# Both attentions of a decoder layer in one block, and the scatters of the expert stage two at a time

## The diff under test

The two attentions become functions that return their five programs, and one block runs first the one, then the other, with one barrier behind both. The parts of cross-attention's start that touch no memory of self-attention that is still used are called from inside self-attention: `first_loads` (weights, gains, context parts 0 and 1, batch 0 of `x1`) at step 123 on SP, `first_halves` at step 131 and `first_norm` at step 133 on VectorE. `finished` makes ScalarE and GpSimd wait for all of self-attention, its stores too; `psum_left` makes TensorE wait for the last addition. Some buffers change places in memory. In the expert stage the last batch's row scatters and the tiles' scatters each wait for the one two before. The semaphores of the scatters are made outside the attentions. In the diff, changes of indentation alone are left out.

```diff
+    LOADS_AT = STEPS * B - 5
+    HALVES_AT = STEPS * B + 3
+    NORM_AT = STEPS * B + 5
...
-        with nc.Block() as block:
-            @block.sync
-            def _(sp):
+        def run_sync(sp, first_loads):
...
+                if s == LOADS_AT:
+                    weights_used(sp)
+                    first_loads(sp)
...
+                if s == HALVES_AT:
+                    first_halves(dve)
+                if s == NORM_AT:
+                    first_norm(dve)
...
-        nc.all_engine_barrier(sems_to_clear=range(sems[0].num, sems[-1].num + 1))
+
+        def weights_used(eng):
+            eng.wait_ge(fill_psum, fill_at["k", B - 1, PAIRS - 1] + 1)
+
+        def finished(eng):
+            eng.wait_ge(fill_psum, len(what))
+            eng.wait_ge(fill_out, dve_out[-1])
+            eng.wait_ge(x1_out, 16 * B)
+            eng.wait_ge(filled, 16 * (STEPS * B + 1 + TILES * TOP_K))
+
+        def psum_left(eng):
+            eng.wait_ge(fill_out, dve_out[-1])
...
+        def first_loads(sp):
                 sp.dma_start(wkv_raw, wkv_t.rearrange("(c p) n -> p c n", p=P)).then_inc(wkv_in, 16)
-                load(0, 0)
-                load_x(xn, 0, x_norm_in)
+            load(sp, 0, 0)
+            load_x(sp, xn, 0, x_norm_in)
...
+        def run_sync(sp):
+            load(sp, 0, 2)
+            load(sp, 0, 3)
                 sp.wait_ge(wkv_ready, 1)
-                load_x(x_sb, 0, x_in)
+            load_x(sp, x_sb, 0, x_in)
...
+            psum_left(pe)
+            pe.wait_ge(const_ready, 2)
                 pe.wait_ge(wkv_ready, 1)
                 run(-1, False)
+            pe.wait_ge(const_ready, 3)
...
                 act.wait_ge(wkv_in, 16)
                 act.activation(wkv_hi[:], wkv_raw, ACT.Copy).then_inc(wkv_hi_done, 1)
                 for g in range(2):
                     act.wait_ge(ctx_in[g], 16)
                     act.activation(ct_hi[g][:], raw[g][:], ACT.Copy).then_inc(ct0_hi_done, 1)
+            finished(act)
...
+        def first_halves(dve):
+            dve.wait_ge(wkv_hi_done, 1)
+            dve.tensor_tensor(wkv_lo[:], wkv_raw, wkv_hi[:].bitcast(F32), ALU.subtract
+                              ).then_inc(wkv_ready, 1)
+            for g in range(2):
+                dve.wait_ge(ct0_hi_done, g + 1)
+                dve.tensor_tensor(ct_lo[g][:], raw[g][:], ct_hi[g][:].bitcast(F32),
+                                  ALU.subtract).then_inc(ct_ready, 1)
+
+        def first_norm(dve):
+            chain = Chain(dve, first_chain)
+            dve.wait_ge(x_norm_in, 16)
+            layernorm(dve, chain, xn, xn, TT, stats, mean_var, var[:], rstd[:], tmp[:]
+                      ).then_inc(xn_ready, 1)
...
+    IN_FLIGHT = 2
...
-                for t in range(TT):
-                    for k in range(TOP_K):
+                for n in range(TT * TOP_K):
+                    t, k = divmod(n, TOP_K)
+                    if n >= IN_FLIGHT:
+                        pool.wait_ge(sent[n % IN_FLIGHT], 16 * (n // IN_FLIGHT))
                         pool.indirect_dma_start(
                             out=rows, out_offset=bass.IndirectOffsetOnAxis(ap=place_i[:, t, k:k + 1], axis=0),
-                            in_=packed[:, t, :], in_offset=None).then_inc(sent, 16)
+                        in_=packed[:, t, :], in_offset=None).then_inc(sent[n % IN_FLIGHT], 16)
 
                 for t in range(N_TILES):
+                    if t >= IN_FLIGHT:
+                        before = t - IN_FLIGHT
+                        pool.wait_ge(y_sent[before % Y_RING], 16 * (before // Y_RING + 1))
                     pool.wait_ge(own_ready, t + 1)
                     pool.wait_ge(y_ready, t + 1)
...
+        with nc.Block() as block:
+            @block.sync
+            def _(sp):
+                own.sync(sp, first_loads)
+                cross.sync(sp)
...
+            @block.scalar
+            def _(act):
+                own.scalar(act)
+                cross.scalar(act)
+
+            @block.vector
+            def _(dve):
+                own.vector(dve, first_halves, first_norm)
+                cross.vector(dve)
+        nc.all_engine_barrier(sems_to_clear=range(first.num, last.num + 1))
```

More of the change, by code:

```diff
@@ L98, in layernorm, with self_attention @@
     return last
-def self_attention(nc, x, wq, wk, wv, wo, bo, bias_rev, ext_scratch, x1, rows, parts):
+def self_attention(nc, held, x, wq, wk, wv, wo, bo, bias_rev, ext_scratch, x1, rows, parts):
     STEPS = PAIRS * TT
@@ L153, in bank @@
             return ctx.enter_context(nc.psum_tensor("sa_" + name, [P, 512], F32))
[L155 removed]
         def sem(name):
[L158 to L159 removed]
+            return held.enter_context(nc.semaphore("sa_" + name))
         ident = sb("ident", [P, P])
@@ new lines, in run_gpsimd @@
+        def run_gpsimd(pool):
+            pool.memset(ident[:], 0.0).then_inc(zeroed, 1)
+            pool.wait_ge(zeroed, 1)
+            pool.affine_select(out=ident[:], in_=ident[:], compare_op=ALU.not_equal, fill=1.0,
+                               base=0, pattern=[[-1, P]], channel_multiplier=1
+                               ).then_inc(ident_ready, 1)
+            pool.memset(blank[:], 0.0).then_inc(blank_ready, 1)
+            pool.wait_ge(bo_in, 16)
+            for s in range(STEPS * B):
+                b, i = divmod(s, STEPS)
+                for t in (2 * s, 2 * s + 1):
+                    h, r, w = tile_of(t)
+                    col = t % (2 * STEPS)
+                    pool.wait_ge(recip_ready, s + 1)
+                    pool.tensor_scalar(probs[:, t % SLOTS, 0:w], probs[:, t % SLOTS, 0:w],
+                                       recip[:, col:col + 1], None, ALU.mult).then_inc(probs_ready, 1)
+                if i == ADD_BO_AT:
+                    pool.wait_ge(x_in, 16 * (b + 1))
+                    pool.tensor_tensor(x_sb[:], x_sb[:], bo_row[:].unsqueeze(1)
+                                       .to_broadcast([P, TT, D]), ALU.add).then_inc(x_bo_ready, 1)
@@ new lines, in run_tensor, with product, fill, scores @@
+        def run_tensor(pe):
+            def product(out, parts, chunks):
+                n = 0
+                for c in range(chunks):
+                    (a_hi, a_lo), (b_hi, b_lo) = parts(c)
+                    for u, v in ((a_hi, b_hi), (a_hi, b_lo), (a_lo, b_hi)):
+                        last = pe.matmul(out, u, v, start=(n == 0), stop=(n == 3 * chunks - 1))
+                        n += 1
+                return last
+            def fill(this):
+                kind, b, i = this
+                f = fill_at[this]
+                if f >= 2:
+                    wait_out(pe, f - 2)
+                if kind == "xt":
+                    pe.wait_ge(xn_ready, b + 1)
+                    for t in range(TT):
+                        last = pe.transpose(pf[f % 2][:, t * P:(t + 1) * P],
+                                            xn[:, t, i * P:(i + 1) * P], ident[:])
+                elif kind in ("q", "k"):
+                    which = "qk".index(kind)
+                    pe.wait_ge(w_ready, which + 1)
+                    pe.wait_ge(fill_out, dve_out[fill_at["xt", b, KD - 1]])
+                    cols = slice(i * P, (i + 1) * P)
+                    last = product(pf[f % 2][:],
+                                   lambda c: ((w_hi[which][:, c, cols], w_lo[which][:, c, cols]),
+                                              (xt_hi[:, c, :], xt_lo[:, c, :])), KD)
+                elif kind == "v":
+                    half, t = divmod(i, TT)
+                    pe.wait_ge(w_ready, 3)
+                    tok, cols = slice(t * P, (t + 1) * P), slice(half * 512, (half + 1) * 512)
+                    last = product(pf[f % 2][:],
+                                   lambda c: ((xt_hi[:, c, tok], xt_lo[:, c, tok]),
+                                              (w_hi[2][:, c, cols], w_lo[2][:, c, cols])), KD)
+                else:
+                    pe.wait_ge(ot_ready, PAIRS * (b + 1))
+                    pe.wait_ge(wo_in, 16)
+                    for p in range(PAIRS):
+                        last = pe.matmul(pf[f % 2][:, 0:D],
+                                         ot[:, (PAIRS * b + p) % OUTS, i * P:(i + 1) * P],
+                                         wo_sb[:, p, :], start=(p == 0), stop=(p == PAIRS - 1))
+                last.then_inc(fill_psum, 1)
+            def scores(s):
+                h, r, w = tile_of(2 * s)
+                pair = s // TT
+                if r == 0:
+                    pe.wait_ge(fill_out, dve_out[fill_at["k", pair // PAIRS, pair % PAIRS]])
+                if s >= 1:
+                    pe.wait_ge(logits_ready, 2 * s - 1)
+                q = slice(r * P, (r + 1) * P)
+                for n, (u, v) in enumerate(((q_hi, k_hi), (q_hi, k_lo), (q_lo, k_hi))):
+                    for a in range(2):
+                        rows = slice(a * DH, (a + 1) * DH)
+                        last = pe.matmul(ps[(2 * s + a) % SCORES][:, 0:w], u[pair % 2][rows, q],
```

(243 more changed lines are left out.)

1821 lines of the change are left out of this document (773 added, 1048 removed).

## The computation

```python
def reference(x, ctx_1024, ...):
    # self-attention: 16 heads of 64, causal, relative bias; logits / 64
    x = x + _L0_attn_ref(_layernorm(x, axis=-1), Wq, Wk, Wv, Wo, bo, rel_pos_bias)
    # cross-attention: 16 heads of 16; q, k with RMS norm and gains; softmax over 1601 keys
    x = x + _L0_xattn_ref(_layernorm(x, axis=-1), ctx_1024, Wq, bq, Wkv, bkv, q_gamma, k_gamma)
    # experts: softmax over 40, the best 6 of each token with weight score * 2.5;
    # 32 experts are silu(x @ Wg.T) * (x @ Wu.T) @ Wd.T with inner width 128,
    # the other 8 return their input
    x = x + _L0_ffn_ref(_layernorm(x, axis=-1), classifier_weight, score_bias, gate_up_proj, down_proj)
    return x
```

## Baseline

| | |
|---|---|
| median of 3 runs | 1422.22 us (1420.18 to 1429.11) |
| profiled execution | 1421.58 us, its span 1419.8 us |
| busy: PE, DVE, ACT, POOL | 85%, 55%, 58%, 51% |
| self-attention's last matmuls, and cross-attention's first | end near 482.5, start 493.74 us |
| VectorE in cross-attention before it first reads a product: split of weights, of two context parts, norm, gains | 491.76 to 500.1 us |
| first exponential of cross-attention (L1349) | 559.2 us |
| the last batch's 24 row scatters (L1864) | start 1139.9 to 1170.5 us, median 3.9 us to landing |
| the 128 tiles' scatters (L1871) | start 1171.8 to 1370.6 us |

### One profiled run, no edit

How to read it: one execution, slowest core, us unless ns; L and a number is a source line. 1 busy time by engine, 2 the same in 40 slices (tenths; PEclk the granted TensorE clock), 3 DMA queues, 4 the chain that set the end, 5 groups by cost and what they waited for, 6 DMA issues and landing times. The chain is left out here.

```text
span 1419.8 us, 26924 instructions
## 1 busy us (share of the span) xinstructions
PE 1209.9 (85%) x8180; PEld 719.5 (51%) x8180; DVE 781.2 (55%) x2634; ACT 824.5 (58%) x1678; POOL 721.7 (51%) x798
## 2 busy tenths in 40 slices
PE   6999999999999576999899999998895149999950
PEld 4666766776775454433343334332221138888840
DVE  6675566476556286451255135325530368888868
ACT  5666456456556035679767976896895025555520
POOL 2776576566557003554055316511656267555555
PEclk9999999999999887999999999998998569999985
DMA  7976566466455220010011001102322786555557
GB/s 247 346 240 218 177 226 231 168 220 219 147 173 191 86 62 24 18 31 16 3 47 31 16 17 32 33 1 65 107 95 96 270 314 187 168 171 165 171 202 300
DMA packets 148182, 196.22 MB, mean 138 GB/s; under 512 B 13088, under 2 KB 134576, under 8 KB 147008
## 3 DMA queue, kind: packets, MB, share of 16 engines
q1 hardware_dynamic: 137280, 164.08, 34.7%
q0 software_dynamic: 10752, 30.26, 6.0%
HBM read 71.59 MB, written 122.70 MB: 137 GB/s over the span
## 5 line engine op out<-in xcount | busy, mean ns | idle before, releaser
L1349 ACT ACTIVATE xa_probs<-xa_banks 128x1024 f32<-128x1024 f32 (+1 forms) x416 | 402.0, 1045 | 103.7 <-PE xa_banks L1202 102.8
L327 POOL TENSOR_SCALAR sa_probs<-sa_probs,sa_recip 128x128 f32<-128x128 f32 (+3 forms) x256 | 274.9, 1087 | 176.5 <-DVE sa_recip L581 176.3
L460 ACT ACTIVATE sa_probs<-sa_probs,sa_neg_max 128x128 f32<-128x128 f32 (+3 forms) x256 | 141.9, 555 | 148.3 <-DVE sa_neg_max L518 148.2
L1217 PE MATMUL xa_banks<-xa_probs,xa_v_one 128*17 128x512 f32 (+1 forms) x1664 | 221.0, 604 | 6.8 <-ACT xa_q_aug L1297 4.5
L1202 PE MATMUL xa_banks<-xa_q_aug,xa_k_aug 32*128 32x512 f32 (+1 forms) x1664 | 155.9, 449 | 22.9 <-issue 11.7
L1871 POOL DMA_INDIRECT parts<-mo_y,mo_dest x128 | 122.7, 959 | 77.4 <-DVE mo_dest L2122 68.1
L518 DVE CUSTOM_DVE_ANT_0 sa_probs<-sa_ps,sa_toeplitz 128x128 f32<-128x128 f32 (+3 forms) x256 | 115.5, 487 | 38.2 <-PE sa_ps L390 35.3
L1928 PE MATMUL mo_banks<-mo_w_all,mo_xs_t 128*128 x512 | 133.0, 383 | 0.0
L1202 PEld LDWEIGHTS xa_banks<-xa_q_aug,xa_k_aug 32*128 32x128 f32 (+1 forms) x1664 | 62.5, 182 | 117.3 <-ACT xa_probs L1349 77.4
L578 DVE COPY sa_pt<-sa_ptr 128x128 f32<-128x128 f32 (+3 forms) x128 | 62.8, 490 | 103.9 <-PE sa_ptr L401 103.8
L1014 POOL DMA_INDIRECT rows<-xa_k_area,xa_place_i x72 | 70.5, 979 | 65.4 <-DMA rows<-xa_k_area,xa_place_i 36.2
(11 more groups left out here) (308 smaller groups left out, 2380.6 us busy)
## 6 DMA issues: line engine op xcount, KB each, us to landing
rows<-sa_blank SPq DMA_DIRECT2D x128, 548.0 KB, 3.4
mo_xs<-rows SPq DMA_DIRECT2D x128, 137.0 KB, 2.2
parts<-sa_blank SPq DMA_DIRECT2D x96, 128.0 KB, 3.6
mo_w_all<-parts SPq DMA_DIRECT2D x16, 768.0 KB, 15.0
mo_w_all<-in_gate_up_p SPq DMA_DIRECT2D x4, 2048.0 KB, 20.3
xa_raw<-in_ctx_t SPq DMA_DIRECT2D x24, 256.0 KB, 2.8
sa_toeplitz<-extended_bias SPq DMA_DIRECT2D x8, 512.0 KB, 7.5
mo_w_all<-in_down_p SPq DMA_DIRECT2D x4, 1024.0 KB, 22.0
```

What stands on the lines that cost most here:

```text
L327: pool.tensor_scalar(probs[:, t % SLOTS, 0:w], probs[:, t % SLOTS, 0:w], recip[:, col:col + 1], None, ALU.mult).then_inc(probs_ready, 1)
L460: act.activation(probs[:, t % SLOTS, 0:w], probs[:, t % SLOTS, 0:w], ACT.Exp, bias=neg_max[:, i:i + 1], scale=-1.0, accum_out=sums[:, i:i ...
L1217: last = pe.matmul(banks[32 * i:32 * i + XD + 1, 6 + group % 2, :], v_one[b % 2][0:m, c, 4 * g + i, :], probs[0:m, (2 * j + i // 2) % RING ...
L1349: act.activation(probs[0:m, n % RING, :, :], banks[0:m, 2 * (n % 3):2 * (n % 3) + 2, :], ACT.Exp).then_inc(probs_ready, 1)
```

## On the chip

Run time went up by 0.62%.

Measured beside the kernel before, the changed kernel took 1432.9 us (median of 14 runs, 1426.12 to 1435.66) against 1422.59 us (14 runs, 1419.47 to 1429.11). The ratio is 1.0062, with a 95% interval of 1.0044 to 1.0079. The change made the kernel about 0.6% slower. The profiled execution took 1425.68 us (span 1423.9), a little less than the fastest of those 14, so its trace shows the mechanism but some 7 us less of the loss than the median.

What follows compares the result with a forecast made beforehand. At the joint, ScalarE, held until the x1 store landed, was taken to end last; the expert stage should hardly move. Sum: -14.7 + 0.2 - 1 + 0.3 = -15.2, so 1407 us, range 1399 to 1415.

Steps and rivals of the forecast that it cites:

- TensorE's idle 11.3 us between the attentions would go: Joint of the attentions: TensorE need only wait for self-attention's last addition, near 483.2; about 10.5 us of idle time goes.
- the start of cross-attention would come some 14.7 us earlier: Joint: ScalarE, held until the x1 store lands near 486.1, has its third context part at 489.1, 14.7 us earlier.
- the VectorE work inserted into self-attention would cost at most 0.2 us there: End of self-attention: the inserted VectorE work may delay the last output copy by 0.2 us.
- a less crowded queue would speed the first tile's load by 1 us: Start of the expert stage: with a less crowded queue the first tile's load may come 1 us sooner.
- two in flight sustain a scatter every 1.3 us: Expert stage: tiles' scatters come every 1.57 us and land in 2.4 us, so two in flight sustain one in some 1.3 us.
- the last batch's 24 row scatters would end 8 us later and the ring of 16 outputs absorb it: Expert stage: the last batch's 24 scatters, back to back, end some 8 us later; the ring of 16 outputs absorbs this.
- the last scatter may slip by 0.3 us: End of the expert stage: the last scatter may come 0.3 us later.
- The way to end slower that was named: Expert stage: scatters landing in 4.3 us under weights' traffic fill the ring, near 1480 us; slower by over 1%: chance 0.04.

## Review

### Why the prediction was wrong

The forecast was 1407 us, 1.1% faster than the kernel before; the changed kernel took 1432.9 us, 0.6% slower. That it stayed within 1% is the difference of two effects: the joined attentions alone give 0.8%, and the bounds on the scatters take 1.4%.

The main cause: with two in flight, the scatters of the 128 tile outputs became the chain that sets the end. Bounded by the landing of the one two before, a scatter starts on average only every 1.59 to 1.66 us, hardly faster than outputs are made (one in 1.61 to 1.64 us where the attentions are joined or nothing is bounded), so most of the delay with which they begin is carried to the last one: 26.2 us behind the first output, 19.7 behind the last. In the kernel before the last scatter followed the last output by 2.1 us. With the wait on the tiles' scatters removed, and nothing else, the kernel took 1408.35 us, a ratio of 0.9916 to the kernel before, against 1.0062 with it.

- That TensorE's idle 11.3 us between the attentions would go, and the start of cross-attention would come some 14.7 us earlier: right. TensorE waits 0.59 us, the first exponential comes 14.8 us and the expert stage 15.7 us earlier. With the joined attentions alone, and no bound on the last batch's row scatters or on the tiles', the kernel took 1408.18 us, ratio 0.9918 (0.9885 to 0.995); the forecast for the whole change was 1407.
- That the VectorE work inserted into self-attention would cost at most 0.2 us there: right. The last addition of self-attention starts at 482.46 us, not later than the 482.56 of before.
- That a less crowded queue would speed the first tile's load by 1 us: right as far as the traces tell. From the stage's load of `x` to the first output it is 50.5 us instead of 51.5; over all kernels it is 50.0 to 51.2 us where the last batch's row scatters are two in flight, and 51.4 to 51.7 where they are not.
- That two in flight sustain a scatter every 1.3 us: this is the step that failed. The forecast halved the landing of 2.4 us that the kernel before shows. But there most scatters were issued once per tile (1.63 us), in step with the loads of the tiles' rows. Issued from a backlog beside these loads, two in flight, they landed in a median of 2.7 to 3.0 us. By an estimate a pair then takes about 3.0 us and 0.25 us from a landing to the next issue: one in 1.62 us. The 1.3 us did come, but only near the end, where no tile's rows are loaded: there the landing is 2.4 us again.
- That the last batch's 24 row scatters would end 8 us later and the ring of 16 outputs absorb it: mis-sized and wrong. First to last start took 47.7 us instead of 30.6, so 17 us more. The kernel before showed a median landing of 3.9 us for these scatters; with the 0.25 us and halved, that is 2.1 us for each of 23 intervals, an estimate of 48 us that could have been made beforehand. The tiles' scatters began 26.2 us behind the first output instead of 8.1; the ring filled, and VectorE stalled for 3.5 us. A ring absorbs a late start only if the side that empties it is faster than the side that fills it, and it was not. With only the row scatters bounded the kernel took 1408.35 us, against 1408.18 with nothing bounded, a difference that the runs do not resolve; with the tiles' scatters bounded too, bounding the row scatters took the ratio from 0.9974 to 1.0062.
- That the last scatter may slip by 0.3 us: it slipped by 17.6 against the last output.
- The way to end slower that was named, the scatters' landing under load, is what happened. Its size was not: it took the longest landing, 4.3 us, for all of them and came to 1480 us; with the medians of 2.7 to 3.0 us the kernel took 1432.9.

The joined attentions and the bounds add up in sign and roughly in size: bounds without the joint 1.0194, joint without the bounds 0.9918, whose product is 1.011, and both 1.0062. The remaining 0.5%, some 7 us, is about as much as the intervals of the three ratios leave open, and also about what the profiled execution with the bounds alone had lost before its expert stage began (6.7 us), in code that no bound touches; no run tells what made it.

The Trainium skill, "DMA: Bandwidth & Descriptors", section "Anatomy of one DMA — SWDGE (gpsimd) path", gives about 2.0 us fixed plus bytes / 436e3 for a DMA issued from GpSimd, most of the fixed part being the confirmation that the last byte has landed. For 128 x 256 f32, 131,072 bytes, an estimate by that page is 2.3 us, and the traces agree with 2.4 us where nothing else is loaded. By that rule a bound on the scatters in flight is a bound on their rate, since the next must wait out the fixed part too. The traces agree: from a backlog, two in flight went through at one in 1.32 us at best, near the end,, and with three in flight at one in 1.27 us, the pace of the kernels with no bound.

### What to carry to other kernels

A limit of n transfers in flight is a limit on the rate: one per (landing time + issue) / n. Compare that with the rate at which work arrives, and take the landing under the load of the stretch where it will run and for transfers issued from a backlog, not that of a kernel in which they are issued one per tile. If the two rates are equal, a ring in between holds a delay for ever and a larger ring only moves it to the end; three in flight instead of two was enough here.

### What was not expected of the hardware

The scatters landed more slowly in the kernels with two in flight. The DMA view of the stretch from 1200 to 1340 us (count, median us to landing) for the changed kernel, for the one with three of the tiles' scatters in flight, and for the one with no bound:

```profile
parts<-mo_y,mo_dest POOLq DMA_INDIRECT x86, 2.8
...
parts<-mo_y,mo_dest POOLq DMA_INDIRECT x94, 2.7
...
parts<-mo_y,mo_dest POOLq DMA_INDIRECT x86, 2.4
```

The kernel before has 2.4 us there too. These figures fit the backlog better than the bound. With two in flight all scatters of the stretch come from a backlog. With three only those of its first part do: 3.1 us from 1200 to 1250 us, 2.4 us from 1260 to 1340. Without a bound they are issued one per tile, and the 8 scatters of 1165 to 1175 us, when that kernel still had a backlog, read 3.0 us. The figures for three in flight are weak, though, as the trace gives a landing for only 8 of that kernel's 128 scatters. With two in flight the landing falls back to 2.4 us as soon as the loads of the tiles' rows end (the DMA view of the kernel with a ring of 32: 3.0 us from 1200 to 1340 us, 2.4 us from 1357 to 1386 us), so the loads beside them are part of the reason. How a scatter and a load get into each other's way on the DMA engines was not isolated. The Trainium skill, "DMA: Bandwidth & Descriptors", section "SWDGE vs HWDGE vs iDMA", says that DMAs issued from GpSimd and DMAs issued from SP feed different queues inside the same engines, which serve them in turn; these landings are in keeping with it, but no run here shows the turns.

The rate with two in flight also varied from one execution to the next, 1.59 us per scatter in the profiled execution of the changed kernel and 1.64 in that of the kernel with a ring of 32 outputs. Since that chain set the end, one profiled execution showed 4.1 us of loss where the medians show 10.
